# Attention block: two query tiles turned and scored in one stretch of 64-row work, three turning banks, reciprocals turned by a DMA

### What is the reference?

```python
xn = group_norm(x, 32 groups) * norm_g + norm_b          # x: (16, 512, 1024)
qkv = einsum('oc,bcs->bos', qkv_w, xn) + qkv_b[None, :, None]
q, k, v = split(qkv, 3, axis=1)                          # 8 heads of 64 channels
w = softmax(einsum('bhct,bhcs->bhts', q * s, k * s))     # s * s = 1 / sqrt(64)
a = einsum('bhts,bhcs->bhct', w, v)
out = x + einsum('oc,bcs->bos', proj_w, a) + proj_b[None, :, None]
```

### What does the change do?

The unit of the programs is now a period of two tiles. In a period TensorE turns the first tile, scores the two next tiles, turns the second, and then does two blocks of the values and one dense chunk. Three banks serve the two turned tiles and the dense chunk in rotation: the second turn takes one bank that the previous dense chunk left and one that the first turn left. ScalarE drains the dense chunk of the period before at the start of a period. The reciprocals go to DRAM by a DMA that turns them element by element. The bias of the values is multiplied with the projection's weights once and added to the projection's bias, in place of an addition for each half of a head pair's queries. The group-norm products go to a bank of the scores.

```diff
-        recip_dram = nc.dram_tensor("recip_dram", (8, P), F32, kind="Internal").ap()
+        recip_dram = nc.dram_tensor("recip_dram", (2, 8, P), F32, kind="Internal").ap()
         scores = psum("scores", [P, 2, S])
-        turned = psum("turned", [P, 2, HALF])
+        turned = psum("turned", [P, 3, HALF])
         att_acc = psum("att_acc", [P, HALF])
-        dense = psum("dense", [P, HALF])
...
+        def turned_bank(J, tile, bank):
+            return turned[:, (2 * J + 2 * tile + bank) % 3, :]
+
+        def dense_bank(J):
+            return turned[:, (2 * J + 1) % 3, :]
...
         @block.tensor
...
-            def turn_rows():
-
-                nc.tensor.transpose(dense[0:8, 0:P], recip[:, :], ident[:, :]).then_inc(rows_turned, 1)
-
-            def batch(b, first, final):
-                for t in range(TB):
-
-                    pe.wait_ge(probs_ready, TB * b + t + 1)
...
-                        score_tile(t + 2)
...
-                        pe.wait_ge(pT_lo, count)
-                    turn_tile(t)
...
-                            dense_chunk(b, chunk, dense[:, :])
...
-                        for block_of_keys in blocks:
-                            attend(t, block_of_keys)
-                        if t % 8 == 3:
...
-                            turn_rows()
+            def period(b, j, J, first, final):
+                c = 2 * j + 2
+                scored = not (final and j == PERIODS - 1)
+
+                pe.wait_ge(probs_ready, 2 * J + 1)
+                if J:
+
+                    pe.wait_ge(pT_lo, 4 * J)
+                turn_tile(J, 0)
+                if scored:
...
+                    score_tile(c)
+                pe.wait_ge(probs_ready, 2 * J + 2)
+                if scored:
+                    score_tile(c + 1)
+
+                if J == 0:
+                    pe.wait_ge(*drained(-1, BEFORE[-1]))
+                elif chunk_at(b, j - 1):
+
+                    pe.wait_ge(*drained(b if j else b - 1, chunk_at(b, j - 1)))
+
+                pe.wait_ge(pT_lo, 4 * J + 1)
+                turn_tile(J, 1)
+
+                if J >= 4:
...
+                    for s in (2 * (j % 4), 2 * (j % 4) + 1):
+                        attend(half, s, s == ST - 1)
+                if chunk_at(b, j):
+
+                    pe.wait_ge(pT_lo, 4 * J + 2)
+                    dense_chunk(b, chunk_at(b, j), dense_bank(J))
...
         @block.scalar
...
-            def batch(b, first, final):
-                for t in range(TB):
...
-                    for bank in range(2):
-                        turned_hi(b, t, bank)
-                    if not (final and t + 2 >= TB):
-                        exp_tile(b, t + 2)
...
-                            drain_dense(b, dense_base(b) + i, chunk)
+            def period(b, j, J, first, final):
+                scored = not (final and j == PERIODS - 1)
+                chunk = chunk_at(b, j - 1)
+                if chunk:
+                    at_batch = b if j else b - 1
+                    drain_dense(at_batch, dense_count(at_batch, *chunk[1:]), chunk, dense_bank(J - 1))
+                turned_hi(J, 0, 0)
+                turned_hi(J, 0, 1)
...
+                turned_hi(J, 1, 0)
+                if scored:
+                    exp_tile(b, 2 * j + 2)
+                turned_hi(J, 1, 1)
+                if scored:
+                    exp_tile(b, 2 * j + 3)
...
         @block.vector
...
-            def bias_att(b, half):
...
+            def period(b, j, J, first, final):
+                scored = not (final and j == PERIODS - 1)
+                turned_lo(J, 0, 0)
+                if scored:
+                    max_tile(b, 2 * j + 2)
+                turned_lo(J, 0, 1)
+                if scored:
+                    max_tile(b, 2 * j + 3)
+                turned_lo(J, 1, 0)
+                turned_lo(J, 1, 1)
...
         @block.sync
...
-            def spread_rows(b, half):
...
+            def rows_to_dram(half):
+
+                sp.wait_ge(recip_ready, half + 1)
+                if half >= 2:
+                    sp.wait_ge(rows_in, 32 * (half - 1))
+                with nc.allow_non_contiguous_dma(reason="4 KB, turned"):
+                    sp.dma_start(recip_dram[half % 2].rearrange("t q -> q t"), recip[:, :]).then_inc(rows_out, 16)
```

More of the change, by code:

```diff
@@ L36 @@
 W_SCALE = 2.0 ** 8
[L42 to L45, removed]
+PERIODS = 32
+STATS_AT = [1, 2, 5, 6, 9, 10, 13, 14]
+MEAN_AT, VARIANCE_AT, AFFINE_AT = 15, 16, 17
+FOLD_AT = 8
+NORMALISE_AT = [17, 18, 18, 20, 22, 24, 25, 25]
+XN_HI_AT = [21, 21, 22, 22, 24, 25, 26, 26]
+X_AT = [0, 0, 0, 0, 2, 3, 6, 7, 10, 11, 14, 15, 22, 22, 23, 23]
 X_BUFS = 4
-AFFINE_STEP = 30
-QKV = [("q", 0), ("k", 0), ("q", 1), ("k", 1), ("v", 0), ("v", 1)]
+QKV = [("q", 0), ("k", 0), ("k", 1), ("q", 1), ("v", 0), ("v", 1)]
 def begun(count):
@@ L63, in dense_schedule @@
 def dense_schedule():
-    order = [("q", 1, 0), ("k", 1, 0), ("q", 1, 1), ("p", 0, 0), ("k", 1, 1), ("p", 0, 1), ("p", 0, 2), ("p", 0, 3),
[3 rows of a table removed]
[L70 to L76, removed]
+    order = [("q", 1, 0), ("k", 1, 0), ("k", 1, 1), ("p", 0, 0), ("p", 0, 1), ("p", 0, 2), ("p", 0, 3), ("q", 1, 1),
[3 rows of a table added]
+    return [(n, *chunk) for n, chunk in enumerate(order)]
 def attention_block(nc, x, norm_g, norm_b, qkv_wT, qkv_b, proj_wT, proj_b, out):
@@ L97, in attention_block, with signals_of, chunk_at, dense_count @@
     FIRST_DENSE = len(BEFORE)
[L99 to L110, removed]
+    def signals_of(first, last):
+        kept = [d for d in DENSE if not (first and d[1] == "p") and not (last and d[2] == 4)]
+        if not last:
+            kept += [(MEAN_AT + 0.5, "g", 0, 0), (VARIANCE_AT + 0.5, "g", 0, 1)]
+        if first:
+            kept.append((FOLD_AT + 0.5, "f", 0, 0))
+        return sorted(kept)
+    def chunk_at(b, j):
+        if j < 0:
+            return chunk_at(b - 1, j + PERIODS) if b else None
+        chunk = DENSE[j]
+        if (b == 0 and chunk[1] == "p") or (b == B - 1 and chunk[2] == 4):
+            return None
+        return chunk
+    def dense_count(b, kind, pair, part):
+        count = FIRST_DENSE + sum(len(signals_of(n == 0, n == B - 1)) for n in range(b))
+        return count + [d[1:] for d in signals_of(b == 0, b == B - 1)].index((kind, pair, part)) + 1
     with ExitStack() as ctx:
@@ L235, in x_of, with drained @@
             return x_in[:, n % X_BUFS, :]
+        def turned_bank(J, tile, bank):
+            return turned[:, (2 * J + 2 * tile + bank) % 3, :]
+        def dense_bank(J):
+            return turned[:, (2 * J + 1) % 3, :]
         def first_bank(i):
-            return scores[:, 1, 0:HALF] if i >= 2 and i % 2 == 0 else dense[:, :]
+            return scores[:, 1, 0:HALF] if i >= 2 and i % 2 == 0 else dense_bank(-1)
         def last_proj_bank(part):
-            return scores[:, 0, 0:HALF] if part % 2 == 0 else dense[:, :]
+            return scores[:, part % 4 // 2, part % 2 * HALF:(part % 2 + 1) * HALF]
+        def drained(b, chunk):
+            _, kind, pair, part = chunk
+            if kind == "p":
+                return proj_biased, N_PROJ * b - N_PROJ + part + 1
+            if kind == "g":
+                return gn_done, 20 * b + (33, 37)[part]
+            return qkv_full, 24 * b + 6 * pair + QKV.index((kind, part)) + 1
         def proj_place(part):
@@ L253, in attention_block, with in_order @@
         block = ctx.enter_context(nc.Block())
-        def in_order(batch):
+        def in_order(period):
             for b in range(B):
-                batch(b, b == 0, b == B - 1)
+                for j in range(PERIODS):
+                    period(b, j, PERIODS * b + j, b == 0, b == B - 1)
         @block.tensor
@@ L287, in dense_chunk @@
                     last = nc.tensor.matmul(bank[:, 0:CT], group_mean[:, :], src, start=True, stop=True)
+                elif kind == "f":
+                    pe.wait_ge(w_ready, len(W_PARTS) + 1)
+                    pe.wait_ge(v_bias_split, 2)
+                    for o in range(CT):
+                        for c in range(CT):
+                            last = split_product(bank[:, o:o + 1], lambda i: w_proj[:, i, c, o * P:(o + 1) * P],
+                                                 lambda i: v_bias[:, i, c:c + 1], c, CT)
                 elif kind == "v":
@@ L308, in dense_chunk @@
                 else:
-                    if kind == "q" and pair == 4:
+                    if pair == 4 and (kind, part) in (("q", 0), ("k", 1)):
                         pe.wait_ge(xn_lo, 8 * b + 8 + 4 * (part + 1))
@@ L313, in dense_chunk @@
                         pe.wait_ge(w_ready, 1 if kind == "q" else 2)
+                    if is_batch(b, 0) and pair == 1 and (kind, part) == ("q", 0):
+                        pe.wait_ge(w_ready, len(W_PARTS))
                     o = (0 if kind == "q" else C) + h * P
@@ L351, in turn_tile @@
                         rows = slice(bank * HD, (bank + 1) * HD)
```

(269 more changed lines are left out.)

194 lines of the change are left out of this document (42 added, 152 removed), and 6 rows, old and new, of the table order.

### Where does the old version spend its time?

The page is one execution under the profiler, slowest core; times in us unless marked ns, Lnnn a source line. Parts: engine busy times, 40 slices in busy tenths (PEclk is TensorE's granted clock), DMA queues, the critical chain, the costliest instruction groups (busy, mean ns, idle before and its releaser), DMA issues.

```text
span 3540.5 us, 92870 instructions
## 1 busy us (share of the span) xinstructions
PE 3482.4 (98%) x39616; PEld 1951.2 (55%) x39616; DVE 2976.3 (84%) x4423; ACT 2669.1 (75%) x4873; POOL 929.2 (26%) x794
## 2 busy tenths in 40 slices
PE   6999999999999999999999999999999999999998
PEld 3555555555555555555555555555555555555554
DVE  7888888888888888888888888888888888888885
ACT  5777777777777777777877777777777777777775
POOL 3122322323223232222322223232232322323222
PEclk9999999999999999999999999999999999999999
DMA  3122221222212222122221212222122221222112
GB/s 108 40 58 67 64 88 37 73 76 64 88 32 81 67 61 88 43 80 58 68 84 55 73 51 83 67 61 82 40 80 71 69 85 35 70 79 61 52 35 84
DMA packets 185884, 235.12 MB, mean 66 GB/s; under 512 B 18560, under 2 KB 112768, under 8 KB 185472
## 3 DMA queue, kind: packets, MB, share of 16 engines
q1 hardware_dynamic: 185472, 229.20, 21.9%
HBM read 136.33 MB, written 34.08 MB: 48 GB/s over the span
## 4 chain that ended last, share of the span: by engine, by line
PE 96%; DVE 2%; ACT 0%; issue 0%; POOL 0%; DMA 0%; POOLq 0%; SPq 0%; DVEq 0%
PE dense L266 39%; PE scores L330 21%; PE att_acc L340 20%; PE turned L352 15%; DVE pT L606 1%; PE dense L359 1%; DVE neg_max L599 1%; PE scores L266 0%; PE dense L287 0%; ACT pT L494 0%; POOL xn L776 0%; DVE stats L565 0%; DVE w_qkv L726 0%; DMA pT<-x 0%; DMA k_swap<-k_nat 0%
## 5 line engine op out<-in xcount | busy, mean ns | idle before, releaser
L599 DVE TENSOR_REDUCE neg_max<-scores 128x1 f32<-128x1024 f32 x1024 | 1251.6, 1222 | 505.2 <-PE scores L330 495.1
L494 ACT ACTIVATE pT<-turned 128x512 f16<-128x512 f32 x2048 | 1111.4, 594 | 538.5 <-PE turned L352 532.7
L606 DVE TENSOR_TENSOR pT<-turned,pT 128x512 f16<-128x512 f32 x2048 | 1308.3, 680 | 13.8 <-ACT pT L494 9.3
L483 ACT ACTIVATE probs<-scores,neg_max 128x1024 f32<-128x1024 f32 x1024 | 1145.0, 1118 | 11.1 <-DVE neg_max L599 11.0
L330 PE MATMUL scores<-k_nat,q_nat 64*128 64x512 f16 x3072 | 839.5, 380 | 4.3 <-DMA k_swap<-k_nat 2.8
L330 PE MATMUL scores<-k_swap,q_swap 64*128 64x512 f16 x3072 | 839.5, 380 | 0.0
L352 PEld LDWEIGHTS turned<-ident,probs 64*128 64x128 f32 x16384 | 644.9, 139 | 295.1 <-DVE pT L606 165.0
L340 PE MATMUL att_acc<-pT,v_sb 128*64 128x512 f16 x6144 | 764.6, 384 | 0.0
L352 PE MATMUL turned<-ident,probs 64*128 64x64 f32 x16384 | 695.5, 225 | 26.3 <-DVE pT L606 26.3
L266 PE MATMUL dense<-xn,w_qkv 128*128 128x512 f16 x3048 | 703.7, 381 | 1.4
L266 PEld LDWEIGHTS dense<-xn,w_qkv 128*128 128x128 f16 x3048 | 278.4, 98 | 321.0 <-issue 5.9
(11 more groups left out here) (65 smaller groups left out, 1701.3 us busy)
## 6 DMA issues: line engine op xcount, KB each, us to landing
x_in<-x SPq DMA_DIRECT2D x240, 256.0 KB, 3.4
q_swap<-q_nat SPq DMA_DIRECT2D x128, 256.0 KB, 3.7
recip_rows<-recip_dram SPq DMA_DIRECT2D x256, 128.0 KB, 3.0
resid<-x SPq DMA_DIRECT2D x128, 256.0 KB, 3.3
out<-out_sb SPq DMA_DIRECT2D x128, 256.0 KB, 2.4
k_swap<-k_nat SPq DMA_DIRECT2D x128, 128.0 KB, 2.4
att<-att_spare SPq DMA_DIRECT2D x32, 256.0 KB, 3.1
pT<-qkv_wT SPq DMA_DIRECT2D x3, 768.0 KB, 8.5
```

Source lines behind the costliest of these rows:

```text
L483: nc.scalar.activation(probs[:, t % 2, :], scores[:, t % 2, :], ACT.Exp, bias=neg_max[:, t % 4:t % 4 + 1], accum_out=row_sum[:, t // 8 % 2 ...
L494: nc.scalar.activation(pT[:, t // 8 % 2, 0, :, t % 2, q0:q0 + HD], turned[:, bank, :].rearrange("p (s q) -> p s q", q=HD), ACT.Copy).then_ ...
L599: nc.vector.tensor_reduce(neg_max[:, t % 4:t % 4 + 1], scores[:, t % 2, :], AX.X, ALU.max, negate=True).then_inc(max_ready, 1)
L606: split = nc.vector.tensor_tensor(part[1], turned[:, bank, :].rearrange("p (s q) -> p s q", q=HD), part[0], ALU.subtract)
```

### How fast was the old version?

| what | value |
|---|---|
| median of 3 runs | 3544.29 us (3543.19 to 3544.64) |
| profiled execution: time, span | 3542.22 us, 3540.5 us |
| mean granted TensorE clock | 0.997 |
| busy PE (TensorE matmul) | 3482.4 us, 98% |
| busy DVE (VectorE) | 2976.3 us, 84% |
| busy ACT (ScalarE) | 2669.1 us, 75% |
| busy POOL (GpSimd) | 929.2 us, 26% |
| chain that ended last: PE, DVE | 96%, 2% |
| of it dense L266, scores L330, att_acc L340, turned L352, reciprocals L359 | 39%, 21%, 20%, 15%, 1% |

### What happened to the run time?

Slower: a run takes 11.0% more time than it did.

The changed kernel takes 3931.26 us (3928.23 to 3937.97), the kernel before 3543.78 us (3543.19 to 3544.64): ratio 1.1096, interval 1.1077 to 1.1115. It is 387 us slower, outside the predicted range of 3455 to 3585 us.

A forecast was written before the change was run, and what follows sets the result against it. TensorE was taken to bound the kernel, busy 98% of the span. From 3544 us, 26 (reciprocals' turn) and 56 (one switch) came off and 51 (stall) was added: 3513 us; likeliest 3515, between 3455 and 3585.

The forecast's parts named there:

- the sum: Whole kernel: 3544 - 26 - 56 + 51 = 3513 us.
- the turn of the reciprocals: Every fourth period on TensorE: its 0.20 us leaves TensorE, 128 times, 26 us gained.
- drain, copy and split in a row: Before a period's second turn: ScalarE's drain 0.69, copy 0.62, split about 0.65; with semaphores about 2.1 us.
- TensorE's work against it: While the second turn's bank is awaited: one turn and two scores, about 2.0 us.
- 0.1 us of stall: TensorE's wait at each period's second turn, about 51 us lost in 512 periods.
- one switch less: One of two changes from full-height work to 64 rows goes: about 0.11 us a period, 56 us gained.
- The rival named in the prediction: Jitter from ScalarE's drain through VectorE's maxima to the turn: stall 0.3 us a period, about 3615 us; slower had chance 0.32.

### Why was the prediction wrong?

The prediction was 3515 us, slightly faster; measured were 3931 against 3544.

**Main cause, not in the sum at all: the DMA that turns the reciprocals.** The prediction counted the turn of the reciprocals as leaving TensorE, 26 us gained, and gave the DMA that took its place no price. That DMA moves 4 KB as 1024 elements of 4 bytes, and took 10.8 us where it stood in the chain. Behind it, in the one queue that SyncE feeds, stand loads and stores of 256 KB. SyncE also waits for it before it issues the next store; the drain of a projection chunk waits for that store's buffer, ScalarE's copies for the drain, and the second turn for a copy. Sent as 128 rows of 32 bytes (to the wrong queries), the same 4 KB landed in 1.8 us and the changed kernel fell from 3931 to 3667 us: 264 of the 387 us lost. Put alone into the kernel before, the turning DMA cost 220 us.

The wait in SyncE's order is only one of the ways in which the slow transfer costs time. With that wait moved two periods later the kernel took 3992 us, and a store issued 2.37 us behind the transfer took 11.82 us to land. In the changed kernel itself a load of 256 KB, issued 0.59 us behind it, took 10.8 us, against a median of 3.3 with plain rows. Whether the elements' size or their turned order counts was not separated, nor whether another queue would have kept the loads and stores clear of it.

The Trainium skill, DMA: Bandwidth & Descriptors, Queues, rings and completion order, says that on each DMA engine descriptors are consumed in ring order; the late store fits this (11.82 us, against a median of 2.6 with the plain rows). The same page, Rules for kernel authors, warns of a transpose by a plain DMA with a rearranged access pattern and puts the difference to the hardware's transpose at 19 times. No run here used that transpose; against plain rows, which is another comparison, the trace shows about six times (10.8 to 1.8).

A part of that loss is the clock. Behind 4.11 us of idle TensorE its granted clock was 0.74 in the next 6 us, and a stretch of values took 2.39 us, not 1.42. Over the run TensorE was busy 3582 us, against 3498 for the same matmuls with plain rows: some 84 of the 264 us.

**Second cause: the wait at the second turn, of the right kind, too small in the sum.** The prediction had drain, copy and split in a row, about 2.1 us from the end of the dense chunk, and that was right: 2.13. It set TensorE's work against it as 2.0 and took 0.1 us of stall. But in the trace the first turn starts 0.09 us before the chunk's shown end, so the second turn starts 2.22 us behind the first. A first turn and two scores take 1.94 us, measured to the start of the values in the kernel where the values come next. The stall is 0.28 us, or 143 us in 512 periods, where 51 were taken. With the values ahead of the second turn and the plain rows, the period fell from 6.97 to 6.70 us and the kernel from 3667 to 3540: 127 us. Draining the dense chunk later could hardly have shortened this wait: in the trace the copy starts 0.04 us after the first turn ends, and it needs that turn as well as the drain. That was not run.

**The gain from one switch less did not come.** The prediction took 0.11 us a period, 56 us, from a dense chunk of 2.59 ahead of another against 2.70 ahead of scores. In the changed kernel the values ahead of a dense chunk take 1.42 and the chunk 2.71, the same as when 64-row work follows each. In the kernel before, with scores next:

```profile
2002.30 1.42 PE att_acc L340 x12
2003.71 0.76 PE scores L330 x6
```

So the 0.11 us could not be carried over from two dense chunks to values and a dense chunk. A likely reason, which no run separates, is that between two dense chunks nothing changes shape, while the values work on half the columns and the chunk on all. The Trainium skill, TensorEngine Tiling (Array Packing), Key Properties, says that changing the tiling mode drains TensorE; that 1.42 us is not shorter before a dense chunk fits this, but no run here shows the drain by itself. The kernel with the values between the turns leaves the 64-row work twice in a period, as the kernel before does, and its period is no longer for it: 6.70 us, where the commonest period before takes 6.68.

Without the switch and with the measured stall the prediction's own sum would have been 3544 - 26 + 143 = 3661 us, and the kernel without the turning DMA took 3667. That they agree so closely is in part luck: without the stall too the sum is 3518, and the kernel with both causes taken out took 3540. Some 20 us of loss are in neither sum.

The rival named in the prediction, a stall of 0.3 us a period, was nearly the size of the second cause. It was put down to jitter; in the trace nearly every period has it, with the second turn 2.21 or 2.22 us behind the first in 418 of 512.

### To carry over

Price what takes over the work, not only what is relieved of it: a DMA off the path can still delay what stands behind it in its queue, and as elements of 4 bytes 4 KB took 10.8 us where a 256 KB store takes 2.6. A transfer that buffers are waiting for should not be issued behind a slow one; waiting later for the slow one did not help here. When a step is regrouped, count both paths to the next shared buffer from the same moment, and look for independent work (here the values) to put where the shorter path waits.

### Not expected of the hardware

- A 4 KB transfer turned by 4-byte elements took 10.8 us; as 32-byte rows it took 1.8. Its own packets were short (8 ns each): what kept the DMA engines half busy at 35 GB/s was the load behind it, whose 2 KB packets took 452 ns each on average.
- Values (128 rows, half the columns) cost 1.42 us a two-block stretch, whether a full-width chunk, scores or a turn came next.
- Behind one idle stretch of 4.11 us TensorE's granted clock was 0.74 over 6 us, and values took 2.39 us there, not 1.42: this stall cost more than its length.
